# One TensorE count for all checks, and another order of the last batches' work, in a cross-attention kernel

**Profile.** How to read it: one execution, slowest core, us unless ns; L and a number is a source line. 1 busy time by engine, 2 the same in 40 slices (tenths; PEclk the granted TensorE clock), 3 DMA queues, 4 the chain that set the end, 5 groups by cost and what they waited for, 6 DMA issues and landing times.

```text
span 158.2 us, 3316 instructions
## 1 busy us (share of the span) xinstructions
PE 144.7 (91%) x1249; PEld 95.5 (60%) x1249; DVE 121.8 (77%) x194; ACT 92.0 (58%) x125; POOL 85.2 (54%) x131
## 2 busy tenths in 40 slices
PE   7898999999999999999999999999999988889980
PEld 7666655566657566656656566666666656466430
DVE  6258775777786889678985898788967898998982
ACT  3235665574649382877469464968287746568420
POOL 5000508150624136674947764873667487895983
PEclk9999999999999999999999999999999999999997
DMA  5597000400042000501050014201020100010013
GB/s 158 185 285 261 12 0 0 168 35 0 0 127 78 0 2 14 189 0 66 6 197 2 4 66 125 74 4 66 5 66 2 66 0 4 0 68 0 4 66 133
DMA packets 8527, 10.05 MB, mean 63 GB/s; under 512 B 696, under 2 KB 6208, under 8 KB 8512
## 3 DMA queue, kind: packets, MB, share of 16 engines
q1 hardware_dynamic: 7968, 9.58, 18.6%
q10 hardware_dynamic: 544, 0.26, 0.6%
HBM read 7.74 MB, written 2.10 MB: 62 GB/s over the span
## 4 chain that ended last, share of the span: by engine, by line
PE 68%; DVE 14%; ACT 8%; POOL 4%; issue 3%; DVEq 0%; ACTq 0%; POOLq 0%
PE m_ps L509 19%; PE m_ps L578 10%; PE m_ps L527 9%; PE s_ps L537 8%; PE m_ps L606 6%; PE s_ps L543 4%; PE m_ps L585 4%; ACT prob L826 4%; ACT o_sb L833 3%; DVE y L1015 3%; DVE stats L1020 3%; PE m_ps L598 2%; PE s_ps L630 2%; DVE s_copy L931 2%; DVE attn L995 2%
## 5 line engine op out<-in xcount | busy, mean ns | idle before, releaser
L392 POOL TENSOR_SCALAR_AFFINE_SELECT prob<-prob 128x512 f32<-128x512 f32 (+1 forms) x48 | 36.5, 789 | 54.2 <-ACT prob L826 54.2
L826 ACT ACTIVATE prob<-s_ps,bias 128x2048 f32<-128x2048 f32 (+1 forms) x32 | 47.6, 1540 | 4.9 <-DVE bias L937 4.9
L931 DVE TENSOR_SCALAR_CACHE_REDUCE s_copy<-s_ps 128x3072 bf16<-128x3072 f32 x13 | 43.6, 3352 | 7.6 <-PE s_ps L537 7.6
L537 PE MATMUL s_ps<-qz,kT_b 32*128 32x256 f32 (+1 forms) x192 | 31.9, 482 | 1.1 <-DVE kT_b L1040 0.6
L942 DVE TENSOR_TENSOR all_nonzero<-s_copy,all_nonzero 128x3072 bf16<-128x3072 bf16 x14 | 24.5, 1748 | 0.0
L537 PEld LDWEIGHTS s_ps<-qz,kT_b 32*128 32x128 f32 x192 | 15.3, 183 | 12.6 <-ACT prob L826 8.2
L543 PE MATMUL s_ps<-qz,kT_b 32*128 32x256 f32 x128 | 22.5, 426 | 0.1
L578 PE MATMUL m_ps<-prob,v 128*32 128x256 f32 x240 | 19.2, 391 | 0.0
L509 PE MATMUL m_ps<-xT_b,wq 128*128 128x256 f32 x64 | 16.8, 406 | 2.1 <-ACT o_sb L833 1.4
L833 ACT COPY o_sb<-m_ps 128x256 f32<-128x256 f32 x30 | 11.2, 373 | 9.1 <-PE m_ps L585 9.1
L527 PE MATMUL m_ps<-wv,cT_b 128*128 128x256 f32 x64 | 15.9, 392 | 0.4 <-ACT o_sb L833 0.2
(11 more groups left out here) (114 smaller groups left out, 202.4 us busy)
## 6 DMA issues: line engine op xcount, KB each, us to landing
xT_b<-in_xT_dram SPq DMA_DIRECT2D x8, 256.0 KB, 3.2
cT_b<-in_cT_dram SPq DMA_DIRECT2D x8, 256.0 KB, 3.7
x_b<-in_x_dram SPq DMA_DIRECT2D x8, 256.0 KB, 3.0
out_dram<-z SPq DMA_DIRECT2D x6, 256.0 KB, 2.1
wv<-in_WvT_dram SPq DMA_DIRECT2D x1, 256.0 KB, 3.0
wo<-in_WoT_dram SPq DMA_DIRECT2D x1, 256.0 KB, 4.6
out_dram<-y SPq DMA_DIRECT2D x2, 128.0 KB, 1.7
out_dram<-z SPq DMA_DIRECT2D x2, 128.0 KB, 1.8
```

The source lines that it names most:

```text
L392: pool.affine_select(out=diag, in_=diag, compare_op=ALU.is_ge, fill=0.0, base=0, pattern=[[0, n] for n in free] + [[1, P]], channel_multip ...
L537: return nc.tensor.matmul(s_ps[:, EARLY_BANK[strip], at:at + (heads.stop - heads.start) * S], kT_b[p][rows, j, 0:P], qz[p][rows, j, heads, ...
L826: nc.scalar.activation(prob[m % 2][:, part], s_ps[:, :, :].rearrange("p a n -> p (a n)")[:, part], ACT.Exp, bias=bias[m % 2][:, :], scale= ...
L931: nc.vector.tensor_scalar(s_copy[m % 2][:, :], flat, SCALE, None, ALU.mult, ALU.max, accum_out=gmax_p[m % 2][:, :]).then_inc(s_max, 1)
```

**Old kernel.**

- time, median of 3 runs: 159.28 us (159.04 to 159.71)
- the profiled execution: its own time, its span: 159.69 us, 158.2 us
- PE busy: 144.7 us (91%)
- DVE busy: 121.8 us (77%)
- ACT busy: 92.0 us (58%)
- POOL busy: 85.2 us (54%)
- chain that ended last, by engine: PE 68%, DVE 14%, ACT 8%, POOL 4%, issue 3%

**Task.**

```python
# B=8, S=256, E=256, H=16 heads of dh=16; x and ctx (8, 256, 256), mask (8,1,1,256)
qh, kh, vh = heads(x @ Wq.T), heads(ctx @ Wk.T), heads(ctx @ Wv.T)
scores = einsum('bhqd,bhkd->bhqk', qh, kh) / sqrt(dh)
scores = where(mask_pad == 0, NEG, scores)
scores = tril(scores)
scores = where(scores == 0, NEG, scores)
attw = softmax(scores, axis=-1)
out = einsum('bhqk,bhkd->bhqd', attw, vh)
out = out @ Wo.T + bo
return layer_norm(out + x, gamma, beta)      # eps 1e-6
```

**Change tried.** The three kinds of checks (scores, pads, denominators) all become ones in bf16 tiles of 128 partitions, and TensorE sums them in one accumulation with a 128x128 matrix of ones; ScalarE adds up a row of it, and VectorE compares the total with its full count. The transpose, two reductions and several small steps are gone, and so is the memset of `all_nonzero`, which step 0 now writes. VectorE checks the denominators of batch L-1 later, and GpSimd adds epsilon to the variance of batch L-2. On GpSimd gamma and beta of batch L-2 are both done ahead of the last triangles, and the bias addition of batch L behind them; the last scaling and offset steps are interleaved with the roots otherwise. TensorE does the maximum transpose of step M-2 one matmul earlier, and orders the last projection otherwise; ScalarE copies the last columns between the two normalisations of batch L-1.

```diff
@@ -79,7 +79,7 @@
         prob = two("prob", [P, SW])
         s_copy = two("s_copy", [P, SW], BF16)
         all_nonzero = sb("all_nonzero", [P, SW], BF16)
-        one_col, total, count_copy = sb("one_col", [P, 1], BF16), sb("total", [1, 1]), sb("count_copy", [1, 512])
+        ones_b, total, count_copy = sb("ones_b", [P, P], BF16), sb("total", [1, 1]), sb("count_copy", [1, 512])
         gmax_p, gmax_a, gmax_b, bias = (two(n, [P, 1]) for n in ("gmax_p", "gmax_a", "gmax_b", "bias"))
         upper, warm = sb("upper", [P, P]), sb("warm", [P, P])
         o_sb = two("o_sb", [P, G, S])
@@ -92,9 +92,9 @@
 
         den_ok = sb("den_ok", [P, T, HEADS])
         pads = sb("pads", [B, S], I32)
-        pad_ok = sb("pad_ok", [B, S])
-        ok = sb("ok", [P, 3])
-        ok1, all_ok = sb("ok1", [P, 1]), sb("all_ok", [1, 1])
+        pad_ok = sb("pad_ok", [P, S], BF16)
+        den_one = sb("den_one", [P, T, HEADS], BF16)
+        ALL_ONES = P * (SW + S + T * HEADS)
         flag = sb("flag", [1, 1], I32)
 
         s_ps = ctx.enter_context(nc.psum_tensor("s_ps", [P, 6, 512], F32))
@@ -111,8 +111,7 @@
         last_aT = [Bk[:, 0:S], s_ps[:, 3, 0:S]]
         last_y = [s_ps[:, 4, 0:E], s_ps[:, 5, 0:E]]
         y6_ps = [A[:, 0:E], A[:, E:2 * E]]
-        count_ps = Bk[0:1, :]
-        ok_ps = s_ps[:, 0, 0:P]
+        count_ps = Bk[:, :]
 
 
         gxT, gcT, gx = sb("gxT", [P, C, S]), sb("gcT", [P, C, S]), sb("gx", [P, T, E])
@@ -302,7 +301,7 @@
         s_xbo, s_y, s_yx, s_st, s_agg, s_var, s_rstd, s_shift, s_z0, s_z1, s_z = sems(
             "s_xbo", "s_y", "s_yx", "s_st", "s_agg", "s_var", "s_rstd", "s_shift", "s_z0", "s_z1", "s_z")
         s_out = sems("s_out0", "s_out1")
-        s_ones, s_ok, s_okt, s_allok, s_flag = sems("s_ones", "s_ok", "s_okt", "s_allok", "s_flag")
+        s_ones, s_ok, s_flag = sems("s_ones", "s_ok", "s_flag")
         s_warm, s_odd, s_late, s_act_warm, s_last_o, s_upper, s_tri_dve, s_count, s_total = sems(
             "s_warm", "s_odd", "s_late", "s_act_warm", "s_last_o", "s_upper", "s_tri_dve", "s_count", "s_total")
         s_gamma6, s_beta6, s_z6, s_last_zero, s_last_tr, s_last_den, s_last_attn, s_var_dve = sems(
@@ -426,7 +425,14 @@
 
             def root_and_shift(b):
                 p = b % 2
-                pool.wait_ge(s_var_dve, 2 * (b - L + 3))
+                if b == L - 2:
+                    pool.wait_ge(s_agg, (b + 1) * T)
+                    after(pool, s_z0, (b - 1) * T)
+                    pool.tensor_scalar(var_e[p][:, :], agg[p][:, :, 1], EPS, None, ALU.add).then_inc(s_var, 1)
+                    pool.wait_ge(s_var, 2 * (L - 2) + 1)
+                    pool.wait_ge(s_var_dve, 1)
+                else:
+                    pool.wait_ge(s_var_dve, 3)
                 pool.tensor_tensor(rstd[p][:, :], var_e[p][:, :], nhalf[:, :], ALU.pow).then_inc(s_rstd, 1)
                 pool.wait_ge(s_rstd, b + 1)
                 after(pool, s_z0, (b - 1) * T)
@@ -434,8 +440,8 @@
 
             def times_gamma(b):
                 p = b % 2
-                pool.wait_ge(s_z0, (b + 1) * T)
-                for i in range(T):
+                for i in range(T):
+                    pool.wait_ge(s_z0, b * T + i + 1)
                     pool.tensor_tensor(z[p][:, i, :], z[p][:, i, :], gamma_b[:, :], ALU.mult).then_inc(s_z1, 1)
 
             def plus_beta(b):
@@ -475,28 +481,33 @@
             triangles(M - 2)
             plus_beta(L - 3)
             root_and_shift(L - 2)
+            times_gamma(L - 2)
+            plus_beta(L - 2)
+            triangles(M - 1)
             add_bias(L)
-            times_gamma(L - 2)
-            triangles(M - 1)
             root_and_shift(L - 1)
-            plus_beta(L - 2)
 
             def last_root(i):
                 pool.wait_ge(s_last_var, i + 1)
                 pool.tensor_tensor(rstd[L % 2][:, i:i + 1], var_e[L % 2][:, i:i + 1], nhalf[:, i:i + 1],
                                    ALU.pow).then_inc(s_last_rstd, 1)
 
-            def finish_tile(i):
+            def last_scale(i):
                 tile = z[(L - 1) % 2][:, i, :]
                 pool.wait_ge(s_z0, (L - 1) * T + i + 1)
                 pool.tensor_tensor(tile, tile, gamma_b[:, :], ALU.mult).then_inc(s_z6, 1)
+
+            def last_offset(i):
+                tile = z[(L - 1) % 2][:, i, :]
                 pool.wait_ge(s_z6, 2 * i + 1)
                 pool.tensor_tensor(tile, tile, beta_b[:, :], ALU.add).then_inc(s_z6, 1)
 
-            finish_tile(0)
+            last_scale(0)
+            last_offset(0)
+            last_scale(1)
             last_root(0)
             last_root(1)
-            finish_tile(1)
+            last_offset(1)
 
             pool.wait_ge(s_flag, 1)
             with pool.If(pool.value_load(flag[0:1, 0:1], min_val=0, max_val=1)):
@@ -610,9 +621,9 @@
             def y_part(dst, columns, i, c, start):
                 return nc.tensor.matmul(dst, columns[:, c, i * P:(i + 1) * P], wo[:, c, :], start=start, stop=(c == C - 1))
 
-            def residual_part(dst, b, i):
+            def residual_part(dst, b, i, start=True):
                 pe.wait_ge(s_xbo, b * T + i + 1)
-                nc.tensor.matmul(dst, ident[:, :], xbo[b % 2][:, i, :], start=True, stop=False)
+                nc.tensor.matmul(dst, ident[:, :], xbo[b % 2][:, i, :], start=start, stop=False)
 
             def last_rows(g, at, bank):
                 for i in range(T):
@@ -721,8 +732,8 @@
             pv_late(2 * m - 1, O_ps[1])
             pe.wait_ge(s_ob, m)
             y_part(A[:, 0:E], attnT, 0, 0, True)
+            spread_max(m)
             y_part(A[:, 0:E], attnT, 0, 1, False).then_inc(s_y, 1)
-            spread_max(m)
             y_part(A[:, E:2 * E], attnT, 1, 0, True)
             y_part(A[:, E:2 * E], attnT, 1, 1, False).then_inc(s_y, 1)
             pe.wait_ge(s_bias, m + 1)
@@ -770,22 +781,28 @@
             pe.wait_ge(s_last_o, 1)
             last_rows(3, 1, last_t[1]).then_inc(s_last_tr, 1)
             pe.wait_ge(s_last_aTc, 1)
-            residual_part(last_y[0], L, 0)
-            y_part(last_y[0], last_attnT, 0, 0, False)
+            y_part(last_y[0], last_attnT, 0, 0, True)
+            y_part(last_y[1], last_attnT, 1, 0, True)
             pe.wait_ge(s_last_attn, 2)
             last_columns(1)
-            residual_part(last_y[1], L, 1)
+            residual_part(last_y[0], L, 0, False)
+            residual_part(last_y[1], L, 1, False)
             pe.wait_ge(s_last_aTc, 2)
             y_part(last_y[0], last_attnT, 0, 1, False).then_inc(s_y, 1)
-            y_part(last_y[1], last_attnT, 1, 0, False)
             y_part(last_y[1], last_attnT, 1, 1, False).then_inc(s_y, 1)
+            pe.wait_ge(s_ok, 1)
+            pe.wait_ge(s_ones, 3)
+            pe.wait_ge(s_last_zero, 3)
+            for k in range(4):
+                nc.tensor.matmul(count_ps, ones_b[:, :], all_nonzero[:, k * 512:(k + 1) * 512], start=(k == 0), stop=False)
+            nc.tensor.matmul(count_ps[:, 0:S], ones_b[:, :], pad_ok[:, :], start=False, stop=False)
+            pe.wait_ge(s_okd, B)
+            nc.tensor.matmul(count_ps[:, 0:T * HEADS], ones_b[:, :], den_one[:, :, :].rearrange("p t h -> p (t h)"),
+                             start=False, stop=False)
             pe.wait_ge(s_last_zero, 4)
-            for k in range(SW // 512):
-                last = nc.tensor.matmul(count_ps, one_col[:, :], all_nonzero[:, k * 512:(k + 1) * 512],
-                                        start=(k == 0), stop=(k == SW // 512 - 1))
+            for k in range(4, 6):
+                last = nc.tensor.matmul(count_ps, ones_b[:, :], all_nonzero[:, k * 512:(k + 1) * 512], start=False, stop=(k == 5))
             last.then_inc(s_count, 1)
-            pe.wait_ge(s_ok, 6)
-            nc.tensor.transpose(ok_ps, ok1[:, 0:1].broadcast_to([P, P]), ident[:, :]).then_inc(s_okt, 1)
 
             pe.wait_ge(s_flag, 1)
             with pe.If(pe.value_load(flag[0:1, 0:1], min_val=0, max_val=1)):
@@ -895,13 +912,17 @@
             act.wait_ge(s_shift, L)
             act.wait_ge(s_y, L * T)
             act.wait_ge(s_st, L * T)
-            for i in range(T):
+
+            def normalise_last_but_one(i):
                 nc.scalar.activation(z[p][:, i, :], y6_ps[i], ACT.Identity, bias=shift[p][:, i:i + 1],
                                      scale=rstd[p][:, i:i + 1]).then_inc(s_z0, 1)
+
+            normalise_last_but_one(0)
             act.wait_ge(s_last_aT, 2)
             nc.scalar.copy(last_attnT[:, 1, :], last_aT[1]).then_inc(s_last_aTc, 1)
+            normalise_last_but_one(1)
             act.wait_ge(s_count, 1)
-            nc.scalar.activation(count_copy[:, :], count_ps, ACT.Identity, bias=0.0, scale=1.0,
+            nc.scalar.activation(count_copy[:, :], count_ps[0:1, :], ACT.Identity, bias=0.0, scale=1.0,
                                  accum_out=total[:, :]).then_inc(s_total, 1)
 
             act.wait_ge(s_flag, 1)
@@ -938,7 +959,10 @@
 
             def score_nonzero(m):
```

(37 more changed lines are left out.)

**Forecast.** Up to about 144.9 us the last batch waits on VectorE's full-width maximum, then the exponential and GpSimd's triangles. 159.28 + 0.3 (later projection) - 0.6 (end) = 159.0 us, range 158.2 to 159.9.

**After the run.** Slower: a run takes 1.1% more time than it did.

The changed kernel takes 161.43 us (median of 4, 161.08 to 161.77), the kernel before 159.44 us (median of 4, 159.04 to 159.71): slower by about 1%, ratio 1.0107, 95% interval 1.0076 to 1.0137. The profiled execution took 161.43 us with a span of 160.0 us, before 159.69 us with 158.2 us. The prediction was 159.0 us.

What follows compares the result with a forecast made beforehand.

Steps and rivals of the forecast that it cites:

- An earlier last maximum: VectorE's last full-width maximum starts about 1.0 us earlier, as the transpose moves ahead and the denominator count and variance addition leave.
- the check and the addition taken out: On VectorE ahead of the last maximum: denominator count about 0.5 us of the chain, variance addition about 0.2 us visible.
- Beta ahead of the triangles held by VectorE's pass: On GpSimd, VectorE's pass holds gamma and beta work about 0.8 us; net, triangles end about 0.3 us earlier.
- The shift 0.8 us later: GpSimd's shift behind the triangles comes about 0.8 us later, with two bias additions, 1.41 us together, ahead of the root.
- The forecast's reading of the kernel before: GpSimd's root took 1.60 us beside VectorE's bf16 pass from 147.23 to 148.44, read as GpSimd being held back.
- The last projection 0.3 us later: The last output projection starts about 0.3 us later: shift about 0.8 us later, ScalarE returning 0.5 us.
- The end gives back 0.6 us: Second scaling ahead of the roots takes 0.7 us off GpSimd's tail; last store, issued at 155.84, goes perhaps 0.3 us earlier.
- Slower with a chance of 0.13, at 160.2 us: Another VectorE pass of about 1.1 us holds GpSimd between the triangles, ahead of bias additions and root; 160.2 us, slower 0.13.

Runs made afterwards that it cites:

- the kernel with the order alone: The kernel before with only the changed GpSimd order of gamma, beta and bias additions around the last triangles; 163.01 us, ratio 1.0169.

**Why the prediction was wrong.**

The main cause of the slower time is GpSimd's new order. It acts in two ways. It lays beta additions ahead of the last triangles and two bias additions between the triangles and the root, which brings the last store 1.2 us later. And, together with the shorter check, it leaves the flag so far ahead of the last store that a packet of instructions behind the flag falls into that store's data, whose end comes later: the tail, from the issue of the last store to the end of the span, is 0.85 us longer than before (1.1 us in another execution).

With the old order and all else changed the kernel took 158.60 us, where the changed kernel took 161.43 us and, on another chip, 160.80 us. The last store was issued 1.20 us earlier, counted from the key copy (VectorE's first copy of keys, the first step that needs data), and the tail was 2.49 us instead of 3.21. With the new order but the flag written behind the second y tile it took 159.76 us: the tail was 2.47 us, the way to the last store unchanged. The rest of the change gains 0.87 us up to the last issue (148.04 us behind the key copy, 148.91 before), so that the last issue came only 0.33 us later than before.

In the forecast's own terms: the last projection was to come 0.3 us later and came 0.55 us later; from there to the last issue 0.6 us were to be gained and 0.22 were; the tail was taken as unchanged, without a word, and grew by 0.85 us. The start of the profiled execution, 0.62 us later, is the fourth term and not the kernel's. 0.55 - 0.22 + 0.85 + 0.62 = 1.80 us, the difference of the two spans.

Point by point:

- **An earlier last maximum, forecast 1.0 us.** Right in kind: 0.82 us, of which 0.33 us came from the transpose moved ahead of a projection matmul (forecast 0.28) and the other 0.49 are put down to the check and the addition taken out (forecast 0.7).
- **Beta ahead of the triangles held by VectorE's pass, net 0.3 us earlier.** Right: the beta additions took 2.01 us instead of 1.42, a hold of 0.59 us (forecast 0.8), and the triangles started 0.22 us earlier. With the old order they started 0.81 us earlier.
- **The shift 0.8 us later.** Right in kind, 1.01 us. The bias additions took 2.37 us, 1.41 us when the bf16 pass beside them was cut to 64 columns. The Trainium skill, "SBUF — State Buffer", section "SBUF: two separate sides", calls the pair of ports that VectorE and GpSimd share "an exclusive lock, not a bandwidth split", taken also by a VectorE operation with two SBUF inputs against a GpSimd operation that reads SBUF. This trace agrees: the two additions grew by 0.96 us, and went back when the pass was cut. The forecast's reading of the kernel before, that the same pass held the root back, is borne out: the root took 1.60 us beside the pass, with the old order put back too, and 0.70 us behind it. So what the new place of the bias additions adds is mainly their own 1.41 us; the hold only moved.
- **The last projection 0.3 us later.** Right in kind, but nearly twice as much: it began 0.55 us later (144.32 us behind the key copy, 143.77 before). ScalarE's copy between the two normalisations gave back 0.46 us (forecast 0.5); the shift's 1.01 us less this is the 0.55.
- **The end gives back 0.6 us.** This is the first step that failed. GpSimd's last addition did end 0.33 us earlier. But the second y tile became the last to be ready: its beta step took 0.87 us, while GpSimd's last addition (0.72 us), begun 0.13 us ahead of it, was running, and before it took 0.48 us. Its store went out 0.53 us later than before, and the last store, issued behind it on the same queue, 0.33 us later instead of 0.3 earlier.
- **The end of the span follows the last issue at the old distance.** Never written down, and the larger miss. The forecast counted the earlier flag as work saved. The flag, 0.85 us earlier from the key copy, also starts every engine's branch over the general path. A packet of instructions came 2.1 to 2.5 us behind the end of the flag's instruction in the five traces of kernels with the new checks (the changed kernel twice, the old order, the late flag, the cut pass); in the changed kernel it came while the last store's data ran. Before, the flag came 0.31 us ahead of the last issue and now 1.48 us; with the old order it is 1.09 us, and with the flag behind the y tile 0.48 us, and both of these have the short tail. So of the 1.17 us by which the flag's lead grew, 0.78 come with the shorter check and the rest with the order. The Trainium skill, "Runtime: NRT & Kernel Launch", section "Instruction fetch mechanics", states that a taken branch to a target outside the loaded pages forces a DMA fetch; the packets on the instruction queue behind the flag agree with it. That the store's packets queue behind the fetch on one DMA engine is a reading of the nine packets that were left over in both traces of the changed kernel, not shown: no view here names the engine.
- **Slower with a chance of 0.13, at 160.2 us.** The way named was a further hold between the triangles. It did not come: they took 2.27 us, as before. What came was the larger step to the shift, a hold at the very end, and the packet of instructions. The range ended at 159.9 us because it had no term for anything behind the last issue.

The 0.62 us between the starts of the two profiled executions are not the change: with the memset taken out and the first check writing the tile, alone in the kernel before, the ratio was 0.9996 (0.997 to 1.0021), and the changed kernel's key copy stood at 7.55 us in one execution and at 6.38 in another. As far as profiled executions can tell for the medians, it is why the first comparison (+1.99 us) shows more than the second, on another chip (+1.18 us), and more than 0.33 + 0.85 = 1.18 us from the trace.

**What to carry to other kernels.**

When an operation is moved behind the critical one to fill an idle stretch ahead of it, ask what then stands between the last producer and the next step of the chain: here 1.41 us of bias additions went ahead of the root, and the hold that had been on the root fell on them. Follow a flag that a branch waits for to its end, and let what the branch sets off come behind the last store's data: here the flag just ahead of that store's issue (0.48 us) did this. A much earlier flag, whose packet would be through before that data begins, was not tried. Compare two traces from a common early event, so that what differs between executions ahead of it is not taken for the change.

**What the hardware showed that was not expected.**

- A single packet of instructions beside the last store moved its end by 0.7 to 1.1 us: 3.21, 3.47 and 3.21 us from last issue to end in three profiled executions with the early flag and the new order, 2.36 to 2.49 us in five without the two together.
- The hold goes both ways: beside a GpSimd addition of 0.72 us that began first, VectorE's `scalar_tensor_tensor`, with two inputs from SBUF, took 0.87 us instead of 0.48. A bf16 `tensor_tensor` of 64 columns took 0.63 us beside GpSimd's last triangle.
- At the start TensorE's first projection matmuls run at two paces. Lines of the first matmuls (ns, least/median/most), first of the changed kernel, then of the one with the flag behind the y tile:

```profile
L520 PE MATMUL m_ps<-xT_b,wq x4: 634/634/712, 4.3 to 5.6; 128*128 128x256 f32 x4
```

```profile
L520 PE MATMUL m_ps<-xT_b,wq x4: 379/380/447, 4.3 to 5.0; 128*128 128x256 f32 x4
```

  The first had its key copy at 7.55 us, the second at 6.27 us, with the same instructions on TensorE up to there. The trace's records of the granted clock begin, at 1.00, only at 6.92 us in the first and at 4.40 us in the second; the 1.00 that the profile prints for the time before stands for no record. In the six traces where that first record begins at 5.74 to 7.13 us, the key copy follows in the same order from 6.93 to 7.62 us; in the two where it begins at 3.98 and 4.40 us, the copy stands at 6.38 and 6.27 us. That TensorE ran at the lower of its levels until then fits both paces and is not shown by a record. The difference is worth up to 1.3 us of the time.
- TensorE with little to do from 151 to 152.6 us was granted 0.51 of its clock for the projection that followed, in the profiled execution of the kernel with the order alone; the matmuls and what waits for them took 1.44 us longer from there to the last issue. Two other executions show the same low mean clock and nearly the same time; the fourth, at 0.995, was 2.2 to 2.4 us faster.
